# Causal scores from float32r high and low parts in 64-row slots, and a W2 block of 128 rows

**Trace summary.** How to read it: one execution, slowest core, us unless ns; L and a number is a source line. 1 busy time by engine, 2 the same in 40 slices (tenths; PEclk the granted TensorE clock), 3 DMA queues, 4 the chain that set the end, 5 groups by cost and what they waited for, 6 DMA issues and landing times. The chain is left out here.

```text
span 4400.8 us, 88504 instructions
## 1 busy us (share of the span) xinstructions
PE 3967.8 (90%) x34732; PEld 3129.6 (71%) x34732; DVE 2651.1 (60%) x5038; ACT 2004.6 (46%) x3671; POOL 1853.7 (42%) x1616
## 2 busy tenths in 40 slices
PE   5885999759994499999999999999999999999996
PEld 2653444348883378878887888878888888888885
DVE  2546444354446676676667666677667666776663
ACT  1331233312222355555555555556555555655552
POOL 0000111100001466656665665666665666566561
PEclk9887677679995699999999999999999999999998
DMA  2000000000000210021002110021002100211001
GB/s 84 1 0 11 1 1 1 21 20 19 19 1 11 72 43 19 23 56 50 23 22 56 43 29 21 21 65 43 18 24 56 50 24 22 57 41 29 24 18 52
DMA packets 101725, 131.05 MB, mean 30 GB/s; under 512 B 28492, under 2 KB 73838, under 8 KB 100718
## 3 DMA queue, kind: packets, MB, share of 16 engines
q1 hardware_dynamic: 100830, 121.79, 10.0%
q10 hardware_dynamic: 528, 4.19, 0.2%
HBM read 63.76 MB, written 4.19 MB: 15 GB/s over the span
## 5 line engine op out<-in xcount | busy, mean ns | idle before, releaser
L1924 POOL TENSOR_TENSOR l_norm<-l_norm,l_minus_half 128x16 f32<-128x16 f32 x192 | 603.3, 3142 | 42.1 <-DVE l_norm L1973 31.0
L1704 PE MATMUL psum<-l_wq_hi,l_xT_hi 128*128 128x512 f32 x1152 | 506.2, 439 | 15.6 <-DVE l_xT_lo L1955 13.5
L1915 POOL TENSOR_TENSOR l_rot<-l_raw,l_turn 128x256 f32<-128x256 f32 x384 | 286.1, 745 | 549.9 <-ACT l_raw L1846 524.2
L1921 POOL TENSOR_TENSOR l_qr<-l_qr,l_rot 128x512 f32<-128x512 f32 x384 | 498.8, 1304 | 43.9 <-DVE l_qr L1964 23.1
L1706 PE MATMUL psum<-l_wq_hi,l_xT_lo 128*128 128x512 f32 x1152 | 457.7, 397 | 0.0
L1705 PE MATMUL psum<-l_wq_lo,l_xT_hi 128*128 128x512 f32 x1152 | 456.3, 396 | 0.0
L1869 ACT COPY l_probT<-psum 128x512 f32<-128x512 f32 x384 | 220.9, 589 | 437.8 <-PE psum L1747 437.6
L1845 ACT ACTIVATE l_sq<-psum 128x512 f32<-128x512 f32 x384 | 229.5, 598 | 318.6 <-PE psum L1706 305.3
L1777 PE MATMUL psum<-l_wo,l_oT 128*128 128x256 f32 x1536 | 347.2, 379 | 0.8 <-ACT l_oT L1874 0.8
L1796 PE MATMUL psum<-l_y_hi,l_w_hi 128*128 128x256 f32 x1056 | 316.8, 300 | 26.0 <-DVE l_h L2031 26.0
L1964 DVE TENSOR_TENSOR l_qr<-psum,l_turn 128x512 f32<-128x512 f32 x384 | 261.5, 682 | 114.8 <-ACT l_raw L1846 114.6
(11 more groups left out here) (287 smaller groups left out, 9304.7 us busy)
## 6 DMA issues: line engine op xcount, KB each, us to landing
l_v_even<-l_v_odd SPq DMA_DIRECT2D x168, 264.0 KB, 3.7
l_stage<-L_ffn_Wqkv SPq DMA_DIRECT2D x72, 256.0 KB, 3.2
ex_w<-L_ffn_w SPq DMA_DIRECT2D x16, 512.0 KB, 5.0
l_wo<-L_ffn_Wo SPq DMA_DIRECT2D x6, 1024.0 KB, 5.6
l_xs<-x_all SPq DMA_DIRECT2D x96, 64.0 KB
l_xs<-x_all SPq DMA_DIRECT2D x96, 63.5 KB
xa_wkv<-L_xattn_Wkv ACTq DMA_DIRECT2D x1, 4096.0 KB
l_stage<-L_ffn_W SPq DMA_DIRECT2D x12, 341.0 KB, 4.2
```

What stands on the lines that cost most here:

```text
L1704: nc.tensor.matmul(dst, xT_tile(xT_hi, d, t), wq_hi[:, d, cut], start=(d == 0), stop=False)
L1915: nc.gpsimd.tensor_tensor(r3[:, :, 0:HALF], q3[:, :, HALF:DH], sn[:, :, 0:HALF].to_broadcast([P, 8, HALF]), ALU.mult)
L1921: nc.gpsimd.tensor_tensor(qr[:, n % 4], qr[:, n % 4], rot[:, n % 2], ALU.add).then_inc(add_done, 1)
L1924: nc.gpsimd.tensor_tensor(norm[:, n % 4], norm[:, n % 4], minus_half[:], ALU.pow).then_inc(pow_done, 1)
```

**Old kernel.**

| what | us |
|---|---|
| median of 3 runs (4402.51 to 4410.64) | 4405.45 |
| the profiled execution's own time | 4402.91 |
| its span | 4400.8 |
| TensorE busy in the span | 3967.8 |
| VectorE, ScalarE, GpSimd busy | 2651.1, 2004.6, 1853.7 |
| GpSimd, a product of two float32 tiles of 128x256 (mean of one) | 0.745 |

**Computes.**

```python
# causal attention, layer 0, H = 16, HD = 16
q, k, v = split(rmsnorm(layernorm(x)) @ w_qkv)
q, k = rope(q), rope(k)
scores = einsum('bhqd,bhkd->bhqk', q, k) / sqrt(HD)
attn = softmax(where(causal, scores, -inf))
y = einsum('bhqk,bhkd->bhqd', attn, v) @ w_o
...
# feed-forward part of a local layer, DIM_INNER = 682
a, gate = split(layernorm(x) @ W1 + b1)
x = x + a * gelu(gate) @ W2 + b2
```

**Patch.** Each rotated value is split into a high part (rounded to float32r) and a low part (the rest). A head takes 64 columns: for q the three groups of 16 are high, low, high, and for k they are high, high, low, so that one float32r product over 48 rows sums three of the four partial products. The negated maximum takes two more rows, high and low, which makes 50 rows for "second". ScalarE writes the high parts (two instructions a tile), GpSimd the low ones (two a tile). A tile now has 16 transposes in four PSUM tiles rather than 8 in two, and the second transposition of q has 8 rather than 4. The parts of k have one buffer. `z` holds one batch instead of four, `y` shares the buffer of `zr`, and `causal` that of `cosd`. `v` has 17 columns a head instead of 32. The planned times of the engines' lists are new. In the local layers W2's last block has 128 rows, of which the added ones are zero.

```diff
+PARTS = 64
+MOST = 3 * HD
+HP = HEADS * PARTS // P
...
-        qk = sb("qk", [P, T, 2 * HEADS, SLOT])
-        qT = sb("qT", [P, 2, HC, S])
-        kT = sb("kT", [P, 2, HC, S])
+        q_parts = sb("q_parts", [P, T, HEADS, PARTS], F32R)
+        k_parts = sb("k_parts", [P, HEADS, PARTS], F32R)
+        qT = sb("qT", [P, 2, HP, S], F32R)
+        kT = sb("kT", [P, 2, HP, S], F32R)
...
                     elif kind in ("qkT", "aug"):
...
-                            mm = nc.tensor.transpose(dst[:, c * P:(c + 1) * P], qk[:, t, head:head + HPC, :].rearrange("p h d -> p (h d)"), ident[:])
+                            mm = nc.tensor.transpose(dst[:, c * P:(c + 1) * P], src[:, head:head + 2, :].rearrange("p h d -> p (h d)"), ident_r[:])
...
                     elif kind == "first":
...
-                                r = SLOT * (2 * hp + k)
-                                mm = nc.tensor.matmul(both[k][:, j * keys:(j + 1) * keys], qT[r:r + HD, b % 2, c, t * P:(t + 1) * P],
-                                                      kT[r:r + HD, b % 2, c, 0:keys], start=False, stop=(j == len(cs) - 1), skip_group_check=True)
+                                rows = slice(PARTS * k, PARTS * k + MOST)
+                                mm = nc.tensor.matmul(both[k][:, j * keys:(j + 1) * keys], qT[rows, b % 2, 2 * c + hp, t * P:(t + 1) * P],
+                                                      kT[rows, b % 2, 2 * c + hp, 0:keys], start=False, stop=(j == len(cs) - 1), skip_group_check=True)
...
                     elif kind == "second":
...
-                            r = SLOT * (2 * hp + i)
+                            rows = slice(PARTS * i, PARTS * i + MOST + 2)
...
+                    elif kind == "high":
+                        t, cd = n % T, cosd[:, n % 2].rearrange("p (h d) -> p h d", d=HD)
+                        act.wait_ge(rope_done, n + 1)
+                        if n >= T:
+                            act.wait_ge(aug_full, 2 * (n - T) + 2)
+                        if n > 0:
+                            act.wait_ge(qkt_full, 4 * n)
...
+                        nc.scalar.copy(q_to, cd[:, 0:HEADS, None, :].to_broadcast(twice)).then_inc(high_done, 1)
+                        nc.scalar.copy(k_to, cd[:, HEADS:2 * HEADS, None, :].to_broadcast(twice)).then_inc(high_done, 1)
...
+                    elif kind == "low":
+                        pool.wait_ge(high_done, 2 * n + 2)
+                        nc.gpsimd.tensor_tensor(q[:, :, HD:2 * HD], cd[:, 0:HEADS], q[:, :, 0:HD], ALU.subtract).then_inc(low_done, 1)
+                        nc.gpsimd.tensor_tensor(k[:, :, 2 * HD:3 * HD], cd[:, HEADS:2 * HEADS], k[:, :, 0:HD], ALU.subtract).then_inc(low_done, 1)
...
                     elif kind == "z":
+                        if n > 0:
+                            dve.wait_ge(x_done, n)
+                            dve.wait_ge(y_done, T * n)
...
                     elif kind == "ffn":
...
-                            rows_in = P if i < FC - 1 else FR + 1
-                            mm = nc.tensor.matmul(dst[:, 0:D], h[0:rows_in, i, (n % 2) * P:(n % 2 + 1) * P], w2[0:rows_in, i, :],
+                            mm = nc.tensor.matmul(dst[:, 0:D], h[:, i, (n % 2) * P:(n % 2 + 1) * P], w2[:, i, :],
```

More of the change, by code:

```diff
@@ L397 @@
 HPC = P // SLOT
+PARTS = 64
+MOST = 3 * HD
+HP = HEADS * PARTS // P
+VS = HD + 1
+NEAR = 4
 HC = HEADS // HPC
@@ L411 @@
     "PE": {
[L412 to L424, removed]
+        "zT": [-820, -218],
+        "qkv": [581, 961, 1877, 1948],
+        "v": [919, 1316, 1471, 2534],
+        "qkT": [1508, 1574, 1703, 1781, 2410, 2455, 2694, 2731, 3095, 3148, 3149, 3178, 3619, 3917, 4709, 5738],
+        "first": [2586, 2752, 3045, 3250, 3330, 3445, 4229, 4241, 4378, 4719, 5362, 5706, 5753, 5817, 6007, 6166, 6185, 6585, 7497, 7658, 7698, 8301],
@@ new lines @@
+        "aug": [4361, 5634, 6142, 6431, 7550, 7881, 8392, 8393],
+        "second": [9654, 10535, 10599, 10721, 10919, 11289, 11323, 11385, 11883, 11893, 12497, 12622, 12928, 13313, 13578, 14214, 14310, 14494, 15096, 15652, 15792, 15814, 15858, 15972, 16171, 16190, 16833, 17297, 17499, 17502, 17533, 17577],
+        "sum": [12900, 14905, 16897, 18313],
+        "o1": [18438, 18657, 19150, 19412],
+        "o2": [19203, 19804, 20293, 20300],
+        "project": [19860, 20408, 20598, 21236],
+        "yT": [23276, 24254],
@@ L425 @@
+        "logits": [27498],
     },
     "ACT": {
[L427 to L432, removed]
@@ L433 @@
-        "o2": [18403, 18491, 19350, 20770],
-        "yT": [24707, 25973],
+        "high": [1188, 2032, 2987, 3632],
+        "zT": [-508, -446],
+        "v": [988, 1546, 1827, 2697],
+        "qkT": [1952, 1954, 2094, 2185, 2600, 2673, 2876, 3051, 3542, 3733, 3922, 3992, 4117, 4365, 4367, 4715],
+        "aug": [4381, 5101, 5469, 7003, 7213, 7225, 8239, 9008],
+        "exp": [10311, 10710, 10983, 10984, 11124, 11495, 11782, 11863, 12261, 12359, 12690, 13217, 13518, 13640, 14058, 14235, 14357, 14455, 14611, 14650, 14806, 14817, 14925, 14931, 15103, 15356, 15755, 15817, 15828, 16083, 16134, 16278],
@@ L435 @@
+        "sum": [13312, 15144, 16830, 18077],
+        "o2": [19148, 19723, 20364, 20487],
+        "yT": [23706, 24476],
     },
     "DVE": {
[L437 to L449, removed]
+        "stats": [-10103],
+        "mid": [-2340],
+        "zr": [-1509],
+        "z": [15900],
+        "rope": [591, 1672, 1876, 2067],
+        "max": [2253, 2929, 3257, 3363, 3372, 3436, 3538, 3545, 3632, 3802, 4348, 4552, 4660, 4982, 5144, 5337, 5864, 6753, 7027, 7214, 7553, 7710],
+        "neg": [3271, 4264, 6912, 7934],
+        "scale": [19101, 19332, 19358, 19658],
@@ L450 @@
+        "add": [19788, 20007, 20627, 21768],
+        "post": [21774],
+        "y": [22678],
+        "x": [24285],
+        "logits": [27881],
     },
     "POOL": {
+        "low": [1650, 2250, 2850, 3450],
         "pow1": [-900],
@@ L471, in causal_attention @@
         rope = sb("rope", [P, T, 2, HD])
-        causal = sb("causal", [P, P])
         causal_bf = sb("causal_bf", [P, P], BF16)
+        ident_r = sb("ident_r", [P, P], F32R)
         minus_half = sb("minus_half", [P, T])
         stats = sb("stats", [P, T, 6])
-        mv = sb("mv", [P, 2, T, 2])
-        r1 = sb("r1", [P, 2, T])
+        mv = sb("mv", [P, NEAR, T, 2])
+        r1 = sb("r1", [P, NEAR, T])
         r2 = sb("r2", [P, 2, T])
@@ L481, in causal_attention @@
         pr = sb("pr", [P, 2, T])
-        z = sb("z", [P, B, T * D])
+        z = sb("z", [P, T * D])
         zr = sb("zr", [P, T * D])
-        y = sb("y", [P, T * D])
         zT = sb("zT", [P, DC, S])
         cosd = sb("cosd", [P, 2, 2 * D])
-        rot = sb("rot", [P, 2, 2 * D])
-        qk = sb("qk", [P, T, 2 * HEADS, SLOT])
-        qT = sb("qT", [P, 2, HC, S])
-        kT = sb("kT", [P, 2, HC, S])
-        v = sb("v", [P, 2, T, HEADS, SLOT])
+        causal = cosd[:, 0, 0:P]
+        rot = sb("rot", [P, 2 * D])
+        q_parts = sb("q_parts", [P, T, HEADS, PARTS], F32R)
+        k_parts = sb("k_parts", [P, HEADS, PARTS], F32R)
+        qT = sb("qT", [P, 2, HP, S], F32R)
+        kT = sb("kT", [P, 2, HP, S], F32R)
+        v = sb("v", [P, 2, T, HEADS * VS + SLOT - VS])
         most = sb("most", [P, T, HEADS])
@@ L515, in _ @@
                 sp.dma_start(rope[:], w["rope0"].rearrange("(t p) k d -> p t k d", p=P)).then_inc(wload, 16)
-                sp.dma_start(causal[:], w["causal"]).then_inc(wload, 16)
+                sp.dma_start(causal, w["causal"]).then_inc(wload, 16)
                 sp.wait_ge(wload, 16 * 6)
@@ L521, in _ @@
                 nc.gpsimd.memset(minus_half[:], -0.5).then_inc(setup, 1)
-                nc.gpsimd.memset(v[:], 0.0).then_inc(setup, 1)
-                pool.wait_ge(setup, 3)
-                nc.gpsimd.memset(v[:, :, :, :, HD:HD + 1], 1.0).then_inc(setup, 1)
+                nc.gpsimd.memset(v[:], 1.0).then_inc(setup, 1)
             @block.vector
             def _(dve):
-                nc.vector.memset(qk[:], 0.0).then_inc(setup, 1)
-                dve.wait_ge(setup, 3)
-                nc.vector.memset(qk[:, :, HEADS:2 * HEADS, HD:HD + 1], 1.0).then_inc(setup, 1)
+                nc.vector.memset(q_parts[:].bitcast(F32), 0.0).then_inc(setup, 1)
+                nc.vector.memset(k_parts[:].bitcast(F32), 1.0).then_inc(setup, 1)
+                nc.vector.tensor_copy(ident_r[:], ident[:]).then_inc(setup, 1)
                 dve.wait_ge(wload, 16 * 6)
-                nc.vector.tensor_copy(causal_bf[:], causal[:]).then_inc(setup, 1)
+                nc.vector.tensor_copy(causal_bf[:], causal).then_inc(setup, 1)
                 dve.wait_ge(setup, 6)
@@ L537, in causal_attention @@
         pair_turn, pair_free, turn, free = {}, [], {}, []
+        others = {step: sum(1 for kind, n in dve_order[0:i] if kind == {"zr": "y", "y": "zr"}[step[0]])
+                  for i, step in enumerate(dve_order) if step[0] in ("zr", "y")}
```

(103 more changed lines are left out.)

8 lines of the change are left out of this document (5 added, 3 removed).

**Forecast.** TensorE was taken to bound the kernel in both the causal stage and the local layers; 4405 less 140 (causal stage) less 25 (local layers) gave 4240 us, 8 times in 10 between 4165 and 4325.

**After the run.** The edit saved 2.8% of the run time.

| | us |
|---|---|
| before, median of 4 runs (4396.34 to 4410.64) | 4403.98 |
| after, median of 4 runs (4279.23 to 4283.47) | 4282.05 |
| ratio after to before, 95% interval | 0.9721, 0.9705 to 0.9736 |

A forecast was written before the change was run, and what follows sets the result against it.

The forecast's parts named there:

- TensorE bounds the stage: Causal stage: TensorE is busy for 436 of 470 us; VectorE and ScalarE, near 195 us each, stay below some 330 us.
- ScalarE's and GpSimd's added work: Causal stage: ScalarE gets 47 us more, to 192; GpSimd, at 69 us, gets 32 times about 0.75 us.
- the score term: Causal stage: first and second score products as float32r fall from 249 us to about 90, minus 160.
- The idle time of TensorE: Causal stage: TensorE loses 130 us of work at the old clock, and the rest must follow; no idle growth named.
- The added transposes: Causal stage: the 192 more transposes cost about what the present 192 do, 31 us.
- a higher clock: Causal stage: denser products may raise the clock, taking TensorE's loss from 130 us to minus 140 for the stage.
- The local layers: W2 products: the 43-row block breaks the stream; padding gives up to 0.33 us for each of 96 tiles, counted as 25 us.
- The rival: Causal chain rope, ScalarE, GpSimd, transposes: 16 tiles stall 12 us each, 190 us return, 4430 us; chance of slower 0.03.

**Why the prediction was right in direction and 42 us too low.**

The forecast was 4240 us in a range of 4165 to 4325, as 140 us less for the causal stage and 25 less for the local layers; measured were 4282 us, 87 and 34 us less.

**The main cause** of the gain is that the causal score products became single float32r passes: TensorE spends 111 us on them instead of 249. With these products put back to float32 on the same rows the kernel took 4342 us instead of 4282, so 60 us of the gain hang on the pass alone, although the clock then rises. The passes are shown to be worth more where the clock hardly moves: with only 16 rows in the first products, which leaves out two of their three partial products, float32 took 4399 us and float32r 4288, 111 us apart, at granted clocks of 0.76 and 0.74. These kernels also split the 87 us of the stage. With float32 and 16 rows in the first products it ended 30 us later than before (the experts start at 983.7 us and not 953.8), so the rest of the causal change, transposes and wider slots among it, costs 30 us. Rows and passes together gain 117: 57 for the rows and then 60 for the passes, or 113 for the passes and then 4 for the rows.

**TensorE bounds the stage: right.** It is busy for 328 of 383 us after, while VectorE and ScalarE have 199 and 186 us. The forecast of ScalarE's and GpSimd's added work, to 192 and some 93 us, was close to the 186 and 90 measured.

**The step that failed is the size of the score term.** The prediction let 249 us of score products fall to about 90; they fell to 111, 21 us less of a gain. It counted columns and allowed loosely for narrow products. But the price of a group does not shrink with its columns: when each pair of second products was issued twice, the second products rose by only 25 us on 56, so 31 us there are a price of 0.245 us for each of 128 groups, and 0.22 to 0.28 at every width. That the price comes from the change between whole-array products and 64-row slots on the way in and out is likely from the local layers, where such a change alone cost 0.30 us; in the causal stage it was not tried apart from weight loads and is not shown.

**The idle time of TensorE was left out.** The prediction took the stage to shrink by what TensorE's busy time loses. Its idle time grew from 34 to 55 us, 21 us. Of that, 15 us are short waits for the maxima of VectorE and the exponents of ScalarE, which free the PSUM banks of the score pairs (22 us after, 7 before). No run shortened those consumers, so that a faster maximum would win these 15 us is only argued. The other 6 us were not followed up.

**The rest of the difference.** The added transposes cost 21 us instead of 31, which gave 10 back. The busy time of TensorE fell by 108 us where scores and transposes alone (138 less, 21 more) give 117, so 9 us are a remainder that no run explains (the times of neighbouring groups overlap, and the overlap counts in both). And the 10 us set down for a higher clock came to nothing of their own, as the measured times hold the clock already. In sum 21 + 21 - 10 + 9 + 10 = 51 of the 53 us by which the stage gained less than forecast.

**The clock: right in sign, but not as something to be added.** The granted clock of the stage rose from 0.70 to 0.76. With float32 products on the same 48 and 50 rows it was 0.87, and the sums of probabilities and values at 512 columns, the same work in both, took 20.2 us where the changed kernel has 27.5. So 48 rows instead of 16 in the first products lifted the clock in float32, from 0.76 to 0.87, and the shorter float32r passes took it back to 0.76. Part of what the shorter passes gained was lost in this way on work that had not changed.

**The local layers: right.** The forecast of 25 us from a broken stream at the 43-row block met 27 us between medians (35 by the ratio) when this part was applied alone. The stretch from the first pass of a W2 product to the next work fell from 2.89 to 2.59 us, and 96 products times 0.30 us are 29 us. A block of 64 rows gained nothing (ratio 1.0003), so 64 rows are no better than 43; it took the whole array.

**The rival** was a stall of the chain from rope over ScalarE and GpSimd to the transposes with one buffer for the parts of k. TensorE's products waited 0.2 us and its weight loads 1.0 us for GpSimd's parts of k in the whole stage. The stall did not come.

**What to carry to other kernels.**

When a product is made shorter, size its new cost from a group with its way in and out, not from its columns: a pair of 512 columns cost 0.43 us of columns (at a granted clock of 0.50) and 0.30 us for being a group. Where products over part of the array stand between products over the whole, a pad of zero rows up to the whole array can save the break, 0.3 us each time here; a pad to half of it saved nothing. And a term for the clock cannot be read from the present rows when the change alters how much of the array is at work and for how long: test it by changing rows and passes one at a time, as here with float32 and float32r, each over 16 and over 48 rows.

**What the runs showed of the hardware.**

More rows in a product of the same columns made the stage faster, which had been expected only as a small effect: in float32, 48 rows instead of 16 in the first score products raised the granted clock of the stage from 0.76 to 0.87 (of 2.4 GHz) and took the kernel from 4399 to 4342 us. In float32r the same step moved the clock from 0.74 to 0.76 and the time from 4288 to 4282 us. With each pair of second products issued twice, the granted clock of the stage was 0.78, against 0.76.

The stall at a block of part of the array did not depend on whether the block had 43 or 64 rows: 428 ns for one pass in both, against 382 ns for the other passes of the same line and 381 ns where all blocks had 128 rows.
